# Layer 1's preparation and its fp4 MLP in one pass over the sequences

### What is the reference?

```python
xn = _layernorm(x); x = x + _L0_attn_ref(xn, ...) + _L0_ffn_ref(xn, ...)
xn = _layernorm(x); x = x + _L1_attn_ref(xn, ...) + _L1_ffn_ref(xn, ...)

# _L1_attn_ref: 16 heads of 8
ckv = _gelu(x @ wkv + bkv)                  # 32 latent columns
v = ckv @ wv + bv
q = _gelu(_apply_rope(x @ wqr + bqr, cos, sin)); k = _gelu(_apply_rope(x @ wkr + bkr, cos, sin))
out = softmax(causal(q @ k.T / sqrt(8))) @ v; return out @ wo + bo

# _L1_ffn_ref: fp4_linear quantizes x and w in blocks of 16 to the grid 0, .5, 1, 1.5, 2, 3, 4, 6
h = silu(fp4_linear(x, w_gate)) * fp4_linear(x, w_up)     # 352 columns
return fp4_linear(h, w_down)
```

### What does the change do?

prepare_layer1 and fp4_mlp become layer1_front, one block with all passes written out instead of loops. In the pass for n, sequence n+1 is ahead (preparation, quantized x, gate and up), sequence n has its h quantized, and sequence n-1 is behind (h transposed and multiplied by w_down). ScalarE normalizes x once, into two buffers, with rstd as scale and shift = -mean*rstd as bias. ScalarE takes two roundings of k from VectorE. PSUM now holds one bank each for gate, up and the transposed h (two before), two for the rotated parts (four before). The fp4 weights are loaded and quantized in the head gates. The last bias is added in the attention of layer 1.

```diff
+    if shift is not None:   # layer_norm_stats
+        nc.vector.scalar_tensor_tensor(shift[:, :], mean[:, :], -1.0, rstd[:, :], ALU.mult, ALU.mult)
 # head_gates, VectorE: between the mean's weights and the mean
+    dve.wait_ge(w_in, 16)
+    scale_blocks(line, nc.vector, wam[:, :], wsc[:, :], wr[:, :], wy[:, :])
+    round_steps(line, nc.vector, wy[:, :], wp[:, :])
+    ...
+    dequantize(nc.vector, wy[:, :], wsc[:, :]).then_inc(w_quant, 1)
     dve.wait_ge(mean_ready, 1)
 # head_gates, TensorE: behind the mean; ScalarE copies the three to wg, wu, wd
+    pe.wait_ge(w_quant, 1)
+    for k in range(3):
+        nc.tensor.transpose(ps_wg[...], wy[...], ident[:, :])
+        nc.tensor.transpose(ps_wu[...], wy[...], ident[:, :])
+        last = nc.tensor.transpose(ps_wd[...], wy[...], ident[:, :])
 # layer1_front, TensorE
+    def gate_up(m, t):
+        if 4 * m + t > 0:
+            pe.wait_ge(s["h_tile"], 4 * m + t)
+        nc.tensor.matmul(ps_g[:, 0:INNER], xqt[:, t * P:t * P + P], wg[:, 0:INNER], start=True, stop=True)
+        nc.tensor.matmul(ps_u[:, 0:INNER], xqt[:, t * P:t * P + P], wu[:, 0:INNER], start=True, stop=True)
+    for n in range(-1, NB + 1):
+        ahead, behind = n + 1 < NB, n >= 1
+        if ahead: latent(n + 1); rotated_part(n + 1, 0); rotated_part(n + 1, 1)
+        if behind: transpose_h(n - 1, 0); transpose_h(n - 1, 1); down(n - 1, 0)
+        if ahead: values(n + 1); rotated_part(n + 1, 2); rotated_part(n + 1, 3)
+        if behind: transpose_h(n - 1, 2); down(n - 1, 1); transpose_h(n - 1, 3); down(n - 1, 2); down(n - 1, 3)
+        if ahead:
+            transpose_xq(n + 1); gate_up(n + 1, 0); gate_up(n + 1, 1)
+            if n + 2 < NB: transpose_xn(n + 2)
+            gate_up(n + 1, 2); gate_up(n + 1, 3)
 # layer1_front, ScalarE, the same loop
+        if ahead: gelu_latent(n + 1)
+        if n + 2 < NB: normalize_tiles(n + 2)
+        if behind: copy_h(n - 1, 0)
+        if ahead: gelu_q(n + 1); round_q(n + 1)
+        if behind: copy_h(n - 1, 1)
+        if ahead: gelu_k(n + 1); round_k(n + 1); round_q_rest(n + 1)
+        if behind: copy_h(n - 1, 2); copy_h(n - 1, 3)
+        if ahead:
+            copy_xqt(n + 1); silu(n + 1, 0); round_k_rest(n + 1); silu(n + 1, 1)
+            if n + 2 < NB: copy_xt(n + 2)
+            silu(n + 1, 2); silu(n + 1, 3)
 # layer1_front, VectorE, the same loop, here = 0 <= n < NB
+        if ahead: quantize_x(n + 1); rotate(n + 1, 0); rotate(n + 1, 1)
+        if here: scale_h(n)
+        if ahead: rotate(n + 1, 2); rotate(n + 1, 3); line.settle(); gated(n + 1, 0)
+        if here: round_steps(line, nc.vector, hy[:, n % 2, :], hp[:, :])
+        if ahead: add_values(n + 1); rest_k(n + 1); gated(n + 1, 1)
+        if here: add_h(n)
+        if ahead: split_k(n + 1); gated(n + 1, 2)
+        if here: subtract_h(n)
+        if ahead: gated(n + 1, 3)
+        if behind: add_down(n - 1)
 # layer1_front, GpSimd, in this order for m = n + 1, then n
+    dequantize x(m); qc += qs (m); kc += ks (m); qrest (m); third part of q (m); dequantize h(n)
 # attention, GpSimd, layer 1, once a sequence
+    nc.gpsimd.tensor_tensor(xs, xs, bc(rowb[:, 3, :], 1, TT), ALU.add).then_inc(s["bias_added"], 1)
```

More of the change, by code:

```diff
@@ L160, in _, with layer_norm_stats @@
                 sp.wait_ge(stored, NB * 16)
-def layer_norm_stats(nc, sem, sb, layer, x, mean, rstd):
+def layer_norm_stats(nc, sem, sb, layer, x, mean, rstd, shift=None):
     with ExitStack() as c:
@@ L592, with attention @@
 BEFORE = {unit: RING[k - 3] for k, unit in enumerate(RING) if k >= 3}
-def attention(nc, sem, layer, x, qm, kh, ident, identb, amask, wo, gpos, nlater, v_all, later, q_img, k_img, ones, qk_in):
+def attention(nc, sem, layer, x, qm, kh, ident, identb, amask, wo, gpos, nlater, v_all, later, q_img, k_img, ones, qk_in, rowb):
     L = f"a{layer}_"
@@ L828, in add_x @@
                     dve.wait_ge(s["wo_done"], n + 1)
+                    if layer == 1:
+                        dve.wait_ge(s["bias_added"], n + 1)
                     xs = x[:, n * TT:n * TT + TT, :]
@@ L975, in _ @@
                             copy_v(q + 1)
+                        if t == 4 and layer == 1 and q % 4 == 0 and q < QUADS:
+                            add_bias(q // 4)
             @blk.sync
@@ L1221, in fp4_mlp @@
         ht = sb("ht", [P, 2, 3 * P])
-        ps_x, ps_g, ps_u, ps_h, ps_d = bank("ps_x"), [bank("ps_g0"), bank("ps_g1")], [bank("ps_u0"), bank("ps_u1")], [bank("ps_h0"), bank("ps_h1")], bank("ps_d")
-        names = ("w_in w_step w_t w_copied q_step x_rounded x_quant x_t xt_ready g_mm silu_ready h_tile h_rounded h_quant h_t ht_ready d_mm x_done x_bo").split()
-        s = {k: sem("g_" + k) for k in names}
+        ps_t, ps_lv, ps_g, ps_u, ps_h, ps_d = [bank(k) for k in ("ps_t", "ps_lv", "ps_g", "ps_u", "ps_h", "ps_d")]
@@ L1225, in fp4_mlp @@
+        ps_r = [bank("ps_r0"), bank("ps_r1")]
+        names = ("w_in xn_ready xn_read xt_ready l_mm lat_ready v_mm v_ready r_mm rotated q_sum k_sum q_ready k_ready "
+                 "q_round k_round q_rest k_rest q_split k_split q_stored k_stored x_rounded x_quant x_t xqt_ready g_mm "
+                 "silu_ready h_tile h_rounded h_quant h_t ht_ready d_mm x_done dve_step").split()
+        s = {k: sem("f_" + k) for k in names}
         with nc.Block() as blk:
@@ new lines, in _ @@
+                sp.dma_start(wkv[:, :], a["wkv"]).then_inc(s["w_in"], 16)
+                sp.dma_start(bkv[:, :], a["bkv"]).then_inc(s["w_in"], 16)
+                sp.dma_start(wv[:, :], a["wv"]).then_inc(s["w_in"], 16)
+                for m in range(NB):
+                    sp.wait_ge(s["q_split"], m + 1)
+                    store_parts(sp, q_img, m, qp, Q_PARTS, s["q_stored"])
+                    sp.wait_ge(s["k_split"], m + 1)
+                    store_parts(sp, k_img, m, kp, K_PARTS, s["k_stored"])
@@ L1307, in _ @@
+                sp.wait_ge(s["q_stored"], NB * STORED)
+                sp.wait_ge(s["k_stored"], NB * STORED)
             @blk.tensor
             def _(pe):
[L1310 to L1315 removed]
@@ L1334, in down, with transpose_xn, transpose_xq @@
-                def down(n, t):
-                    pe.wait_ge(s["ht_ready"], 2 * (n * TT + t + 1))
+                def transpose_xn(m):
+                    pe.wait_ge(s["xn_ready"], TT * (m + 1))
+                    if m > 0:
+                        pe.wait_ge(s["xqt_ready"], m)
+                    for t in range(TT):
+                        done = nc.tensor.transpose(ps_t[:, t * P:t * P + P], xn[:, m % 2, t, :], ident[:, :])
+                    done.then_inc(s["xn_read"], 1)
+                def transpose_xq(m):
+                    pe.wait_ge(s["x_quant"], m + 1)
+                    pe.wait_ge(s["xt_ready"], m + 1)
+                    for t in range(TT):
+                        done = nc.tensor.transpose(ps_t[:, t * P:t * P + P], xy[:, t * P:t * P + P], ident[:, :])
+                    done.then_inc(s["x_t"], 1)
@@ new lines, in latent, with rotated_part @@
+                def latent(m):
+                    pe.wait_ge(s["xt_ready"], m + 1)
+                    if m > 0:
+                        pe.wait_ge(s["v_ready"], m)
+                    nc.tensor.matmul(ps_lv[0:LAT, :], wkv[:, :], xt[:, :], start=True, stop=True).then_inc(s["l_mm"], 1)
+                def rotated_part(m, k):
+                    pe.wait_ge(s["xt_ready"], m + 1)
+                    if 4 * m + k >= 2:
+                        pe.wait_ge(s["rotated"], 4 * m + k - 1)
+                    nc.tensor.matmul(ps_r[k % 2][:, :], w1[:, k, :], xt[:, :], start=True, stop=True).then_inc(s["r_mm"], 1)
@@ new lines, in values @@
+                def values(m):
+                    pe.wait_ge(s["lat_ready"], m + 1)
+                    for t in range(TT):
+                        done = nc.tensor.matmul(ps_lv[:, t * P:t * P + P], lat[:, t * P:t * P + P], wv[:, :], start=True, stop=True)
+                    done.then_inc(s["v_mm"], 1)
+                def gate_up(m, t):
+                    if t == 0:
+                        pe.wait_ge(s["xqt_ready"], m + 1)
+                    if 4 * m + t > 0:
+                        pe.wait_ge(s["h_tile"], 4 * m + t)
+                    nc.tensor.matmul(ps_g[:, 0:INNER], xqt[:, t * P:t * P + P], wg[:, 0:INNER], start=True, stop=True)
+                    nc.tensor.matmul(ps_u[:, 0:INNER], xqt[:, t * P:t * P + P], wu[:, 0:INNER], start=True, stop=True).then_inc(s["g_mm"], 1)
@@ new lines, in transpose_h, with down @@
+                def transpose_h(m, t):
+                    if t == 0:
+                        pe.wait_ge(s["h_quant"], m + 1)
+                    if 4 * m + t > 0:
+                        pe.wait_ge(s["ht_ready"], 2 * (4 * m + t))
+                    for k, (at, w) in enumerate(KT):
+                        done = nc.tensor.transpose(ps_h[0:w, k * P:k * P + P], hy[:, m % 2, t * INNER + at:t * INNER + at + w], ident[:, :])
+                    done.then_inc(s["h_t"], 1)
+                def down(m, t):
```

(261 more changed lines are left out.)

322 lines of the change are left out of this document (62 added, 260 removed).

### What does the profiler show before the change?

The page is one execution under the profiler, slowest core; times in us unless marked ns, Lnnn a source line. Parts: engine busy times, 40 slices in busy tenths (PEclk is TensorE's granted clock), DMA queues, the critical chain, the costliest instruction groups (busy, mean ns, idle before and its releaser), DMA issues. The chain is left out here.

```text
span 1115.3 us, 25387 instructions
## 1 busy us (share of the span) xinstructions
PE 788.0 (71%) x9619; PEld 413.8 (37%) x9619; DVE 768.5 (69%) x1150; ACT 497.6 (45%) x740; POOL 462.7 (41%) x1223
## 2 busy tenths in 40 slices
PE   0777756888888888547760456665378888888884
PEld 0756542343334433213330234444323343334332
DVE  3177857788878876347764589897487777877741
ACT  0144422666666667413220222222136766666662
POOL 1035542566666666214440013213235555555551
PEclk9989985899999999867785687887759999999988
DMA  4024452112111110004443000000111112111102
GB/s 120 7 57 113 136 147 73 46 52 55 46 47 56 50 46 18 2 20 113 127 133 99 1 0 0 0 0 0 30 58 47 46 49 57 46 46 54 50 6 76
DMA packets 57910, 59.33 MB, mean 53 GB/s; under 512 B 11688, under 2 KB 44872, under 8 KB 57808
## 3 DMA queue, kind: packets, MB, share of 16 engines
q1 hardware_dynamic: 56944, 56.98, 18.2%
q10 hardware_dynamic: 864, 0.92, 0.3%
HBM read 29.82 MB, written 27.26 MB: 51 GB/s over the span
## 5 line engine op out<-in xcount | busy, mean ns | idle before, releaser
L782 DVE TENSOR_REDUCE a_nmax<-a_ring 128x2 f32<-128x1024 f32 (+3 forms) x448 | 393.8, 908 | 111.0 <-PE a_ring L667 109.9
L859 ACT ACTIVATE a_probs<-a_ring 128x1024 f32<-128x1024 f32 x320 | 326.9, 1022 | 167.4 <-PE a_ring L684 165.1
L950 POOL TENSOR_SCALAR_AFFINE_SELECT a_probs<-a_probs 128x256 f32<-128x256 f32 (+1 forms) x448 | 191.6, 442 | 224.5 <-ACT a_probs L859 222.4
L700 PE MATMUL a_ps_o<-a_probs,a_vh 128*9 128x256 f32 (+2 forms) x2560 | 190.9, 390 | 40.5 <-ACT a_outt L879 38.4
L655 PE MATMUL a_ring<-kh,qm 48*64 48x512 bf16 (+3 forms) x2048 | 142.1, 334 | 25.1 <-DMA qm<-q_img 18.8
L684 PE MATMUL a_ring<-qm,kh 51*64 51x512 bf16 (+3 forms) x2048 | 137.6, 316 | 31.2 <-DVE a_nmax L782 21.0
L700 PEld LDWEIGHTS a_ps_o<-a_probs,a_vh 128*9 128x9 f32 x2560 | 46.8, 89 | 116.5 <-issue 75.9
L655 PEld LDWEIGHTS a_ring<-kh,qm 48*64 48x64 bf16 x2048 | 44.4, 109 | 122.8 <-issue 82.8
L667 PE MATMUL a_ring<-amask,identb 64*64 64x128 bf16 (+2 forms) x1280 | 87.3, 243 | 0.0
L684 PEld LDWEIGHTS a_ring<-qm,kh 51*64 51x64 bf16 x2048 | 47.3, 109 | 81.9 <-DVE a_nmax L782 34.2
L1349 PE MATMUL g_ps_h<-ident,g_hy 128*128 128x128 f32 (+1 forms) x96 | 22.5, 381 | 54.9 <-POOL g_hy L1198 54.9
(11 more groups left out here) (213 smaller groups left out, 1300.0 us busy)
## 6 DMA issues: line engine op xcount, KB each, us to landing
kh<-k_img SPq DMA_DIRECT2D x128, 96.0 KB, 2.4
qm<-q_img SPq DMA_DIRECT2D x128, 96.0 KB, 2.4
q_img<-c_qp SPq DMA_DIRECT2D x48, 128.0 KB, 2.3
k_img<-c_kp SPq DMA_DIRECT2D x48, 128.0 KB, 2.3
q_img<-f_qp SPq DMA_DIRECT2D x48, 128.0 KB, 2.3
k_img<-f_kp SPq DMA_DIRECT2D x48, 128.0 KB, 2.3
x<-in_x SPq DMA_DIRECT2D x8, 256.0 KB, 6.5
qm<-a_nrows SPq DMA_DIRECT2D x128, 6.0 KB
```

The costliest lines, as they stand in the source:

```text
L700: last = nc.tensor.matmul(ps_o[32 * k:32 * k + VW, c0:c1], vh[:, j, 4 * (m % 4) + k, :], probs[:, m % 2, v, r, c0 + at:c1 + at], start=(j ...
L782: nc.vector.tensor_reduce(out, ins, AX.X, ALU.max, negate=True).then_inc(s["a_reduced"], 1)
L859: nc.scalar.activation(probs[:, m % 2, v, :, :].rearrange("p r t -> p (r t)"), ring[:, SLOT["b", g], :, :].rearrange("p r t -> p (r t)"), ...
L950: nc.gpsimd.affine_select(diagonal, diagonal, [[0, diagonal.shape[1]], [1, P]], ALU.is_ge, 0.0, base=0, channel_multiplier=-1).then_inc(s[ ...
```

### What were the times without the change?

| | us |
|---|---|
| time of the profiled execution | 1117.04 |
| its span | 1115.3 |
| busy: PE, DVE | 788.0, 768.5 |
| busy: ACT, POOL | 497.6, 462.7 |
| 485 to 602 us (preparation of layer 1): busy PE, DVE, ACT, POOL | 71.92, 69.73, 29.53, 42.49 |
| 602 to 628 us (start of the MLP): the same | 10.04, 16.29, 4.82, 1.06 |
| 628 to 779 us (the MLP's turns): the same | 85.60, 133.13, 30.53, 35.09 |
| granted TensorE clock in those three stretches | 0.73, 0.57, 0.80 |
| start of the last bias add on POOL, and its duration | 802.01, 1.26 |
| sum for k on POOL (L1155), mean of 8 | 1.592 |

### Did it help?

New time over old: 0.9715, so faster.

The kernel after takes 1083.45 us (median of four runs, 1078.52 to 1088.23), the kernel before 1115.44 us beside it (four runs). The ratio is 0.9715, with a 95% interval of 0.9661 to 0.9769: 31.8 us less, with an interval of 25.8 to 37.8 us. The two profiled executions have spans of 1086.1 and 1115.3 us, 29.2 us apart.

The account below looks back on a forecast made before the run. The prediction took the order of the work, no full engine, to bound the stage, at 34 us a pass: 1114 - 37 (ends) + 7 (VectorE/GpSimd conflict) + 5 (weights) - 2 (one block fewer) = 1087 us, range 1060 to 1108.

Parts of the forecast that it names:

- The order of the work sets the pace: Fused stage: no engine is full by itself; a pass takes 34 us, no less than the 33.3 us before.
- The chain: Within a pass: k sum ends near 13.5 us, first gated product near 22 us, VectorE idle about 10 us.
- the four gate tiles: End of a pass: four tiles follow one another through one bank each, some 11 us.
- a wait of 10.85 us for its load: Weight quantization before the MLP: VectorE's 10.85 us wait was taken as waiting for the load, and would go.
- The gain is then the ends: Fused stage's first and ending passes: attention can start near 766 us instead of 803 us, 37 us less.
- 7 us come back: Fused stage: VectorE and GpSimd in each other's way add 7 us.
- The weights cost 5 us in the gates: Head gates: quantization fills a 15.6 us idle but waits for a load and precedes nine transposes, 5 us more.
- The bias add costs nothing in the attention: Attention of layer 1: the bias add, 1.27 us on GpSimd at the stage's end before, is counted as nothing.
- One block fewer is worth 2 us: Joining two stages into one block: perhaps 2 us less.
- The other side: Fused pass: table loads and roundings between the Silus make it 39 us, the kernel 1117 us.

### Why was the prediction right?

The change made the kernel 31.8 us faster (1083.45 us against 1115.44 us), where 1087 us, 27 us less, had been forecast. The main cause is the joint between the two old stages. There VectorE had gone from its last split of k to the MLP's first normalization in 20.2 us: a wait of 10.85 us (end of the stores, next block, load of the weights) and 9.3 us of quantization. After the change none of that stands between a sequence's preparation and its MLP. Moving the weights alone took 12.8 us out of this joint and 12.6 us off the time; fusing alone took 23.9 us off the time. The sequences themselves take 266.5 us after and 271.1 us before, so the fused passes as such brought only 4.6 us; a shorter drain brought 6.1 us.

- *The order of the work sets the pace, and a pass takes 34 us, no less than the 33.3 us of before.* Right. Four full passes took 136.4 us, 34.1 us each; all six took 34.8 us on the mean. The chain is the one forecast. The k sum ended 13.0 us into a pass (13.5 forecast), the first gated product started at 22.3 us (22 forecast), VectorE waited 10.7 us for it (10 forecast), and the four gate tiles took 11.9 us (11 forecast). With ScalarE's copies of h's last two tiles put ahead of the k part, and nothing else changed, the wait fell to 5.8 us, the pass to 30.6 us and the kernel to 1063.45 us. With the normalization of x put back on VectorE in that wait, VectorE worked 15.4 us more over the eight passes and they grew by 4.1 us. Part of the four gate tiles' time is the single PSUM bank, as forecast: in the four passes TensorE waited 14.8 us for VectorE to read a gate tile before it could write the next, a wait that the turns of the kernel before, with two banks, don't show among TensorE's. No run put the second bank back, so what it is worth is open.
- *The weight quantization had a wait of 10.85 us for its load.* Misread. The load was issued 7.2 us into that wait and took 3.7 us; with the weights moved and nothing fused, 7.4 us of the joint stayed. The forecast of the time doesn't hang on it, since the fused stage has none of this joint.
- *The gain is then the ends: the attention can start near 766 us instead of 803 us, and 7 us come back because VectorE and GpSimd get in each other's way.* The sum was right, 30 us against 29.1 us between the two traces, but the 7 us were put on the wrong thing. The attention's first load started at 774.45 us. The first pass took 28.9 us, not 25 us, after a start at 487 us, not 485 us, and the six full ones 4.8 us more than forecast. VectorE wasn't slow: it was busy for 20.2 us a pass where 22 us had been estimated. TensorE was, as far as the trace shows; no run changed its clock. In the first pass its granted clock was 0.69, and three of the four gates' matmuls took 1.54 us; the fourth, at the higher level, 0.86 us. The first and the last of the six full passes, at 0.72 and 0.73, took 36.4 and 36.0 us; the four between, at 0.80, 34.1 us each. From VectorE's first work the stage took 287.4 us where 281 us had been added up; that the 7 us nearly cover these 6.4 us is luck.
- *The weights cost 5 us in the gates.* Mis-sized. The load landed 3.25 us after VectorE asked for it, and the quantization ended at 40.55 us, ahead of the mean of x at 43.5 us, so only the nine transposes (2 us) stand in the way. The preparation of layer 0 started at 57.50 us instead of 55.91 us, 1.6 us later, and layer 0's last sum 0.5 us later.
- *The bias add costs nothing in the attention.* Nothing speaks against it: from its first load to the end the attention took 311.7 us in both traces. But an attention that no edit touched took 306.7 to 311.7 us in the traces of the kernel after and of its variants, so a cost of a few us would not be seen.
- *One block fewer is worth 2 us.* This was counted twice: the start at 766 us instead of 803 us already held it.
- *The other side: table loads and roundings between the Silus make the pass 39 us.* It didn't happen. ScalarE's timeline of the kernel after shows why:

```profile
669.27 0.60 ACT L1233 ACTIVATE f_xqt<-f_ps_t 128x512 f32<-128x512 f32 x1 [2.81 <-PE f_ps_t L1135]
669.88 1.28 ACT L1278 ACT_TABLE_LOAD   x1
671.41 0.46 ACT L1278 ACTIVATE f_act_g<-f_ps_g 128x352 f32<-128x352 f32 x1 [0.24 <-PE f_ps_u L1162]
675.46 0.63 ACT L1271 ACTIVATE f_kp<-f_krest 128x512 bf16<-128x512 f32 x1 [3.58 <-DVE f_krest L1370]
675.99 0.45 ACT L1278 ACTIVATE f_act_g<-f_ps_g 128x352 f32<-128x352 f32 x1
```

The table load of 1.28 us starts as soon as the copy of x is done and runs while TensorE multiplies for the gate; the Silu starts 0.24 us behind it. The rounding of k does hold the second Silu, but VectorE has other work in that time and waits only 1.05 us. The Trainium skill (ScalarE: Activation LUTs, What ACT_TABLE_LOAD costs) gives 1283 ns for the load, which the trace confirms, and 1380 ns of drain with it, which this trace doesn't show ahead of the load: it starts 0.01 us after the copy.

Moving the weights to the gates, without fusing, gave 12.6 us; fusing without moving them gave 23.9 us. By the traces their gains overlap in the wait at the joint: with the weights quantized in the fused stage they cost 7.5 us there, as their load is issued with the stage's other loads; the intervals of the times are too wide to show the overlap.

### What carries over to other kernels?

When two stages are fused, write the new pass down per engine in program order and walk its longest chain before counting on the sum of the engines' work: here VectorE's busy time fell by 65 us in the stage (229.8 to 164.9 us, 9.3 us of which only moved to the gates), and the time of the sequences by 4.6 us. Most of the gain lay at the joint of the stages and in the drain (20.2 and 6.1 of 29.1 us), and it can be read from one engine's timeline. A wait that ends with a load need not be the load's: look up when the load was issued. An in-order engine that holds work for two sequences should do first what another engine waits for: moving two copies ahead of three other operations was worth another 21.5 us.

### What did the runs show that was not expected?

TensorE's granted clock differs within one pass. In the kernel after, the gate's matmuls of the first and third tile took 0.86 us and those of the second 1.54 us; the granted clock is 1.00 in the first two stretches and 0.50 in the other, the levels of 2.4 and 1.2 GHz. When the wait ahead of the third transposes was taken away, the third tile's also took 1.54 us, in a shorter pass with the same matmuls (312 in four passes of each): taking away 4.9 us of waiting gave back only 3.4 us a pass on the mean of these four, and 4.4 us on the mean of all six. Why the level falls where it does was not tried.
